# Graph attention on one core: layer normalisation by statistics instructions, bias as a 65th row, adjacency converted in unit order six ahead

## The edit

- Normalisation: instead of sum, subtraction, squares (ScalarE), sum of squares and scaling, VectorE takes `bn_stats` and `bn_aggr` per tile; ScalarE applies scale and shift for the first two quarters, VectorE for the last two.
- The bias becomes row 64 of the projection's weights, against a row of ones in the turned h, so `Wh` holds it; the addition to X on GpSimd goes.
- Of the 11 parameter loads six are issued from ScalarE's queue instead of SyncE's.
- ScalarE copies the sign bias `vc` block by block in the prologue; VectorE's two `vc`/`nvc` instructions are for layers 1 and 2 only. The first two groups of signs are made inside the prologue's loop, the third just behind it. The second batch of u is turned, copied and stored right after the projections.
- Conversion goes in the order in which layer 0 uses the units, all of one block and then all of the next, 6 units ahead instead of 14. The join takes place only when the second block of a pair is converted. ScalarE converts 4 of 16 units from the seventh on.

```diff
-AHEAD = 14
-ACT_LATE = 2
+AHEAD = 6
+ACT_LATE = 1
+JOIN_LATE = 2
+SIGNS_AT, FIRST_SIGNS = (7, 8), 3
...
         def group_of(i):
-            return i // 16, i % 2, i % 16 // 2
+            return i // 16, i // NG % 2, i % NG
         def by_act(i):
-            return i % 4 == 2
+            return i >= AHEAD and i % 16 in (2, 6, 8, 12)
...
+            sp.dma_start(rhs[C:C + 1, 0, 0:C], bias0[0:1, :]).then_inc(params_in, 16)
...
-                        h = turned_h(layer, pair, u)[:, i * P:(i + 1) * P]
-                        last = pe.matmul(bank(k, 1 + i // 2)[:, at + cols.start:at + cols.stop], h, rhs[0:C, 0, cols], start=True, stop=True)
+                        h = hT_first[:, 2 * pair + u, i * P:(i + 1) * P]
+                        last = pe.matmul(bank(k, 1 + i // 2)[:, at + cols.start:at + cols.stop], h, rhs[0:C + 1, 0, cols], start=True, stop=True)
...
-                if layer == 0:
-                    pool.wait_ge(params_in, 16 * 11)
-                    pool.tensor_tensor(X[:, :, :], X[:, :, :], all_tiles(bias_sb), ALU.add).then_inc(x_biased, 1)
...
+            def normalise(n):                                        # ScalarE, quarters 0 and 1
+                act.wait_ge(shift_ready, n + 1)
+                for t in range(quarter(n).start, quarter(n).stop):
+                    last = act.activation(H[:, t, :], X[:, t, :], ACT.Identity, scale=small[:, 2, t:t + 1], bias=small[:, 3, t:t + 1])
+                last.then_inc(h_ready, NB // QUARTERS)
...
+                if b in SIGNS_AT:
+                    act.wait_ge(u_in[0], 16)
+                    group_signs(0, 0, SIGNS_AT.index(b), 0)
...
+            def moments(n):                                          # VectorE
+                t = range(quarter(n).start, quarter(n).stop)
+                dve.wait_ge(x_in[n], 16)
+                for i in t:
+                    last = dve.bn_stats(first_stats[:, i, :], X[:, i, :])
+                link(last)
+                for i in t:
+                    last = dve.bn_aggr(first_mv[:, i, :], first_stats[:, i, :])
+                last.then_inc(var_ready, 1)
...
             for m in range(EARLY + 2):
                 if m < EARLY:
                     q_of(0, m, m, m + 1)
-                if m == 1:
-                    copy_u(0, 0)
-                prep_bits(2 * m)
+                if m + 1 < AHEAD:
+                    convert(m + 1)
                 if 0 <= m - 1 < EARLY:
                     product(0, m - 1)
-                prep_bits(2 * m + 1)
...
-                dve.tensor_scalar(vc[:, :], vu[:, :, 0], cc[:, layer:layer + 1], None, ALU.add)
-                dve.tensor_scalar(nvc[:, :], vu[:, :, 0], cc[:, layer:layer + 1], -1.0, ALU.add, ALU.mult).then_inc(vc_ready, 1)
+                if layer:
+                    dve.tensor_scalar(vc[:, :], vu[:, :, 0], cc[:, layer:layer + 1], None, ALU.add)
+                    dve.tensor_scalar(nvc[:, :], vu[:, :, 0], cc[:, layer:layer + 1], -1.0, ALU.add, ALU.mult).then_inc(vc_ready, 1)
...
                         i = b * NG + g + AHEAD
-                        if layer == 0 and i % 2 == 0 and AHEAD < i <= NB * NG:
-                            join(i // 2 - 1)
+                        if layer == 0 and i - JOIN_LATE < NB * NG and (i - JOIN_LATE) // NG % 2:
+                            join(i - JOIN_LATE)
                         if layer == 0 and i < NB * NG and not by_act(i):
                             convert(i)
```

More of the change, by code:

```diff
@@ L262, in build @@
         linb_w = prep[0:HID, 512:768].rearrange("p (l c) -> p l c", l=2)
-        def squares(t):
-            return mask[:, 2, :].bitcast(F32)[:, 0:T * C].rearrange("p (t c) -> p t c", t=T)[:, t, :]
-        hT_first = mask[:, 3, :].bitcast(F32)[0:C, 0:N].rearrange("p (b w) -> p b w", b=NB)
+        first_stats = mask[:, 2, :].bitcast(F32)[:, 0:T * 6].rearrange("p (t c) -> p t c", t=T)
+        first_mv = small[:, 0:2, :].rearrange("p k t -> p (k t)").rearrange("p (t c) -> p t c", t=T)
+        hT_first = mask[:, 3, :].bitcast(F32)[0:C + 1, 0:N].rearrange("p (b w) -> p b w", b=NB)
         def made_of(layer, k, half):
@@ L285, in sum_rows @@
         def sum_rows(layer):
-            return P if layer else C
+            return P if layer else C + 1
         def turned_h(layer, pair, u):
@@ L312, in group_of, with acts_up_to @@
         def group_of(i):
-            return i // 16, i % 2, i % 16 // 2
+            return i // 16, i // NG % 2, i % NG
         def by_act(i):
-            return i % 4 == 2
+            return i >= AHEAD and i % 16 in (2, 6, 8, 12)
+        def acts_up_to(i):
+            return sum(by_act(k) for k in range(i + 1))
         def wait_converted(eng, i):
-            acts = (i + 2) // 4
+            acts = acts_up_to(i)
             if by_act(i):
@@ L327, in wait_all_converted @@
         def wait_all_converted(eng):
-            for i in range(NB * NG - STAGES, NB * NG):
-                if i % 4 > 1:
-                    wait_converted(eng, i)
+            wait_converted(eng, NB * NG - 1)
+            eng.wait_ge(stage_read_act, acts_up_to(NB * NG - 1))
         def u_batch(layer, n):
@@ L382, in _ @@
                 sp.dma_start(X[:, quarter(n), :], x_v[:, quarter(n), :]).then_inc(x_in[n], 16)
-            for c in (slice(0, C), slice(C, P)):
-                sp.dma_start(rhs[c, :, 0:C], w).then_inc(params_in, 16)
-            sp.dma_start(wT_sb[:, :, :], wT).then_inc(params_in, 16)
+            sp.dma_start(rhs[0:C, :, 0:C], w).then_inc(params_in, 16)
+            sp.dma_start(rhs[C:P, 1:LAYERS, 0:C], w[:, 1:LAYERS, :]).then_inc(params_in, 16)
+            sp.dma_start(attn_sb[:, :], attn).then_inc(params_in, 16)
             sp.dma_start(avu[:, 0, :], a0).then_inc(params_in, 16)
[L387 to L393, removed]
+            sp.dma_start(rhs[C:C + 1, 0, 0:C], bias0[0:1, :]).then_inc(params_in, 16)
             for i in range(NB * NG):
@@ L424, in _ @@
             last.then_inc(prep_psum, 1)
-            pe.wait_ge(const_ready, 1)
+            pe.wait_ge(const_ready, 2)
             def turn(layer, pair, u, half=None):
@@ L480, in _ @@
                     turn_u(0, 0)
+            pe.wait_ge(vu_ready, NB)
+            pe.wait_ge(u_copied, 1)
+            turn_u(0, 1)
             for layer in range(LAYERS):
@@ L540, in sums @@
                         if first and not u:
-                            if g == 1:
+                            if g == 1 and layer:
                                 pe.wait_ge(vu_ready, epi(layer, 0, 0))
-                                if not layer:
-                                    pe.wait_ge(u_copied, 1)
                                 turn_u(layer, 1)
@@ L655, in project_out @@
                     act.copy(by_two(layer, tiles(vu, pair, u), half), made[:, :, :, C:C + 2]).then_inc(vu_ready, 1)
+                if layer < 0:
+                    act.copy(by_two(layer, tiles(vc, pair, u).rearrange("p (t o) -> p t o", o=1), half), made[:, :, :, C:C + 1])
+                if layer < 2:
                     act.copy(by_two(layer, tiles(Wh, pair, u), half)[:, :, :, 0:C], made[:, :, :, 0:C]).then_inc(wh_ready, 1)
@@ L669, in fetch, with group_signs @@
                               ).then_inc(u_in[n % URING], 16)
+            def group_signs(pair, u, g, layer):
+                first = isinstance(pair, int) and (pair, u) == (0, 0)
+                if not layer and first:
+                    act.wait_ge(wh_ready, g + 1)
+                if not (first and g < TSLOTS and layer == 0):
+                    act.wait_ge(neg_ready, unit(layer, pair, u, g) - TSLOTS + 1)
+                act.sem_inc(act_passed, 1)
+                s8 = signs[:, g % TSLOTS, :].bitcast(I8)
+                for jj in range((FIRST_TILES if first else ACT_TILES)[layer]):
+                    j = g * GT + jj
+                    last = act.activation(s8[:, jj * BW:(jj + 1) * BW], urow(layer, pair, u), ACT.Sign, bias=vc[:, j:j + 1])
+                last.then_inc(act_signs, 1)
             def exps(layer, col, m0, m1):
@@ L693, in convert, with copy_first_u @@
                 act.wait_ge(adj_in[i % STAGES], 16 * (i // STAGES + 1))
-                act.activation(edges(pair, g).bitcast(I8), stage(i % STAGES), ACT.Sign, bias=half_one[:, :], scale=-1.0
+                if u and pair * NG + g >= 2:
+                    act.wait_ge(edges_ready, pair * NG + g - 1)
+                to = oddbits[:, g % 2, :] if u else edges(pair, g)
+                act.activation(to.bitcast(I8), stage(i % STAGES), ACT.Sign, bias=half_one[:, :], scale=-1.0
                                ).then_inc(stage_read_act, 1)
-            act.wait_ge(cleared, 4)
[L698 to L702, removed]
+            act.dma_start(wT_sb[:, :, :], wT).then_inc(params_in, 16)
+            act.dma_start(lT_sb[:, :, :, :], lT).then_inc(params_in, 16)
+            act.dma_start(linb_sb[:, :], lin_b).then_inc(params_in, 16)
+            act.dma_start(rhs[0:C, :, C + 2:RW], mlp_w).then_inc(params_in, 16)
```

(126 more changed lines are left out.)

14 lines of the change are left out of this document (8 added, 6 removed).

## The computation

```python
h = jnp.maximum(_layernorm(x), 0.0)              # x: 4096 x 64, adj: 4096 x 4096 int32, 0 or 1
# layer 0
wh = h @ weight_w                                # 64 x 64
e = leaky_relu((wh @ a_src)[:, None] + (wh @ a_dst)[None, :], 0.01)
x = x + softmax(where(adj > 0, e, NEG_INF), axis=1) @ wh + bias
h = jnp.maximum(_layernorm(x), 0.0)
# layers 1 and 2, i = 0, 1: Wh = h @ W[i], slope 0.2, mask adj > 0
h = 0.2 * h0 + 0.8 * elu(softmax(where(mask, leaky_relu(u + v.T + c), NEG_INF), axis=1) @ Wh)
x = x + concatenate([h0, h1, h2]) @ mlp_w + mlp_b
```

## The kernel as it stood

| what | value |
|---|---|
| time, median of 3 runs | 740.07 us (739.71 to 741.35) |
| profiled execution: its own time / its span | 739.21 / 737.4 us |
| PE / DVE / ACT / POOL busy over the span | 608.9 / 614.1 / 495.5 / 97.2 us |
| first matrix multiply of layer 0 (L507) starts | 64.06 us |
| `neg` mask, L1133, and `pos` mask, L1113: mean of one | 717 and 721 ns |
| conversion on ScalarE, L694: count, mean of one | 16, 1996 ns |
| adjacency read | 64 transfers of 1 MB |

### One profiled run, no edit

One profiled execution on the slowest core, in us unless ns is written; L12 is line 12 of the kernel. 1 busy time (PEld: TensorE's weight loads), 2 busy tenths in 40 slices (PEclk: granted clock), 3 DMA queues, 4 the chain that ended last, 5 costly groups with the idle time before them and its releaser, 6 DMA issues.

```text
span 737.4 us, 16408 instructions
## 1 busy us (share of the span) xinstructions
PE 608.9 (83%) x6525; PEld 579.3 (79%) x6525; DVE 614.1 (83%) x1353; ACT 495.5 (67%) x879; POOL 97.2 (13%) x81
## 2 busy tenths in 40 slices
PE   2924579997887987576999999988489999999975
PEld 2714578887886976566999999987389999999965
DVE  5787899999999977399878999997499788877783
ACT  2648795997898995087377777783376866768640
POOL 2231511013021121114000111010020000000000
PEclk9999879999999999877999999999789999999999
DMA  6893688886966200000000000000001000000000
GB/s 251 317 406 142 253 288 312 331 326 239 357 267 257 102 3 16 1 1 22 9 17 16 15 7 11 16 1 16 1 2 29 22 24 2 22 24 24 9 1 15
DMA packets 16199, 76.96 MB, mean 104 GB/s; under 512 B 3002, under 2 KB 4346, under 8 KB 7930
## 3 DMA queue, kind: packets, MB, share of 16 engines
q1 hardware_dynamic: 12512, 69.56, 24.7%
q10 hardware_dynamic: 3610, 6.34, 2.9%
HBM read 74.79 MB, written 1.10 MB: 103 GB/s over the span
## 4 chain that ended last, share of the span: by engine, by line
PE 52%; DVE 22%; ACT 9%; issue 8%; POOL 4%; DMA 3%; SPq 1%; DVEq 0%; ACTq 0%; POOLq 0%
PE ps L507 49%; ACT signs L731 7%; DVE room L1133 3%; DMA room<-adj_dram 3%; DVE room L1113 3%; POOL small L574 2%; DVE S L1024 2%; PE ps L462 2%; DVE mask L818 1%; DVE hn L1073 1%; DVE num L1038 1%; DVE S L1029 1%; DVE yf L917 1%; DVE yf L911 1%; POOL Y L586 1%
## 5 line engine op out<-in xcount | busy, mean ns | idle before, releaser
L731 ACT ACTIVATE signs<-U,vc 128x512 int8<-128x512 f32 x640 | 402.5, 712 | 22.6 <-DMA U<-u_rows_dram 6.9
L507 PE MATMUL ps<-Y,room 128*128 128x195 bf16 x4096 | 372.5, 251 | 49.8 <-DVE room L1113 41.6
L507 PEld LDWEIGHTS ps<-Y,room 128*128 128x128 fp8e4 x4096 | 356.9, 99 | 61.5 <-issue 45.1
L1133 DVE SCALAR_TENSOR_TENSOR room<-mask,signs 128x512 uint32<-128x512 uint32 x192 | 137.7, 717 | 26.6 <-issue 23.3
L1113 DVE SCALAR_TENSOR_TENSOR room<-mask,room 128x512 uint32<-128x512 uint32 x192 | 138.5, 721 | 0.9
L507 PE MATMUL ps<-room 128*128 128x195 bf16 x1024 | 97.3, 256 | 9.2 <-DVE room L1113 5.4
L507 PEld LDWEIGHTS ps<-room 128*128 128x128 fp8e4 x1024 | 91.7, 101 | 12.1 <-issue 6.6
L507 PE MATMUL ps<-Yodd,room 128*128 128x195 bf16 x1024 | 91.2, 249 | 7.1 <-DVE room L1113 6.0
L507 PEld LDWEIGHTS ps<-Yodd,room 128*128 128x128 fp8e4 x1024 | 88.4, 98 | 8.4 <-issue 4.9
L1024 DVE TENSOR_REDUCE S<-ps 128x260 f32<-128x780 f32 (+1 forms) x54 | 44.9, 874 | 35.9 <-PE ps L507 35.9
L970 DVE TENSOR_SCALAR signs<-U,nvc 128x512 uint8<-128x512 f32 x128 | 64.8, 506 | 0.0
(11 more groups left out here) (112 smaller groups left out, 427.4 us busy)
## 6 DMA issues: line engine op xcount, KB each, us to landing
room<-adj_dram SPq DMA_DIRECT2D x64, 1024.0 KB, 7.0
U<-u_rows_dram ACTq DMA_DIRECT2D x24, 256.0 KB, 3.2
X<-x_dram SPq DMA_DIRECT2D x4, 256.0 KB, 3.6
out_dram<-X SPq DMA_DIRECT2D x7, 128.0 KB, 3.1
out_dram<-X SPq DMA_DIRECT2D x2, 64.0 KB, 1.9
rhs<-w_dram SPq DMA_DIRECT2D x2, 48.0 KB, 3.5
rhs<-mlp_w_dram SPq DMA_DIRECT2D x2, 48.0 KB, 2.3
signs<-wT_dram SPq DMA_DIRECT2D x1, 48.0 KB, 2.9
```

The costliest lines, as they stand in the source:

```text
L507: last = pe.matmul(bank(u, i)[:, k * PARTS * E1:(k + 1) * PARTS * E1], weights(s, which, jj, i), yhat(layer, j, k), start=(j == 0 and k == ...
L731: last = act.activation(s8[:, jj * BW:(jj + 1) * BW], urow(layer, pair, u), ACT.Sign, bias=vc[:, j:j + 1])
L1133: dve.scalar_tensor_tensor(out=slot(s, 0), in0=edges(pair, g), scalar=bit, in1=signs[:, g % TSLOTS, :], op0=ALU.bitwise_and, op1=ALU.bitwi ...
```

## Measured

Change in run time: -1.5%.

The kernel after takes 729.56 us (median of 4 runs, 728.22 to 730.19) against 740.11 us of the kernel before: a ratio of 0.9852 with a 95% interval of 0.9833 to 0.9871, or 10.5 us less.

What follows compares the result with a forecast made beforehand. Prologue conversions and adjacency waits were to hold the start, VectorE's conversion to set layer 0's pace from 200 to 240 us. Start -12, first block -7, moved work +5 made -14 us: 726 us, range 716 to 736.

Steps and rivals of the forecast that it cites:

- -12 - 7 + 5 us: Layer 0 and prologue: 12 us kept at the start, 7 gained in the first block, 5 lost to moved work; -14 us.
- The start: Prologue: with 6 units converted ahead instead of 14, layer 0's first products start earlier; 12 us of 20 kept.
- the 20.1 us of adjacency waits: Prologue: the chain stands on adjacency transfers for 9.66 and 10.43 us, which should nearly go.
- the statistics instructions and the missing `vc` and `nvc` shift little: Prologue: the new statistics instructions and the dropped vc and nvc change little of the start; no size given.
- The first block: Layer 0's first block: gains about 7 us without the bias addition and VectorE's wait for ScalarE's conversion.
- GpSimd's addition: First block: the 4.62 us bias addition, beside a mask instruction of 4.90 us (mean 0.72), goes; about 4 us back.
- The second reason: First block: VectorE's 4.45 us wait for ScalarE's conversion, ahead of a join not due yet, goes too.
- The work that comes later: Layer 0: 8 units converted later, six or so on VectorE with four joins, about 10 us of work; cost 5 us.
- The work lands in this last stretch, whose slack takes about half: Layer 0, 240 to 280 us: VectorE busy 35.25, TensorE 35.52 us; slack absorbs about half the moved work.
- Joins gather in the odd blocks and are missing in the even ones: Layer 0's blocks: uneven placing of joins between odd and even blocks, which should roughly cancel.
- The slower side: Start gains 3 us, first block 4, moved work costs 10 or more, waits 2 in four odd blocks: 751 us; slower 0.06.

## Afterwards

### Why the prediction was right, and where its terms were not

The forecast was 726 us (716 to 736) and the kernel took 729.56 us, against 740.1. The mechanism held in the main: the prologue stopped waiting for units that aren't needed yet, GpSimd's long addition no longer slowed VectorE, and the moved work came back later. But its sum of -12 - 7 + 5 us is in truth -17.9 - 6.0 + 14.2 us by the traces. The start was undersized by 5.9 us and the work that comes back by 9.2 us, and the two errors nearly cancelled: that the time came out close is in good part luck.

**The main cause.** The lead of the kernel after (how much earlier than before it reaches the same point of layer 0) is built before block 1, and most of it is handed back in block 6. The first product of layer 0 starts at 46.15 instead of 64.06 us, and the first block, from there to the moment at which VectorE begins to take its sums, takes 37.8 instead of 43.8 us. 23.9 us are gained by then and 14.2 us are lost again in the rest of layer 0, 9.0 of them in block 6. Layers 1 and 2 take the same time. The conversions' new order and lead, made alone, started layer 0 12.1 us earlier and changed the time by a ratio of 1.0012 (0.9998 to 1.0026): alone they are a loan. The rest of the change, made alone with the old conversions, moved the start by only 0.5 us but took 7.9 us off (ratio 0.9892, 0.9864 to 0.9921; 4.0 us between the two traced executions), by a first block of 37.0 us and with nothing due in block 6. Leaving out the bias addition alone, in the kernel before, took 5.4 us off. Together the two parts start 17.9 us earlier, 5.3 us more than the sum of the two apart, and their ratio of 0.9852 is below the 0.9904 that the two make when multiplied: the quicker prologue shows fully only when it doesn't wait for conversions.

**The start: estimated 12 us, measured 17.9.** The prediction kept 12 of the 20.1 us of adjacency waits, and the new conversions gave as much alone (12.1). It then wrote that the statistics instructions and the missing `vc` and `nvc` shift little. This step failed: with the conversions out of the way they and the rest of the prologue's rewriting were worth 5.8 us (51.94 to 46.15). Of that, the first turn of h starts 2.2 us earlier (14.95 us with the conversions alone, 12.75 with the whole change), and the two instructions that are gone took 1.1 and 1.2 us on VectorE, with ScalarE's signs waiting 1.68 us for them. How the 5.8 us divide among the parts wasn't tried.

**The first block: estimated 7 us, measured 6.0.** The size is right, but only one of its two reasons is borne out. The first was GpSimd's addition, at about 4 us. Leaving out GpSimd's bias addition of 4.62 us, in the kernel before, brought block 0's sums 4.9 us earlier: a mask instruction beside it fell from 4.98 to 1.62 us, where its kind takes 0.7. It took that kernel to 736.39 us, ratio 0.992 (0.9891 to 0.9949). The Trainium skill's "GPSIMD Engine Reference", section "Specifications", says that GpSimd shares its SBUF interfaces with VectorE, with contention when VectorE's instruction has two SBUF inputs. The trace agrees: the stretched instruction reads two tiles in SBUF. The second reason, the other 3 us, was that VectorE's wait of 4.45 us for ScalarE's conversion would go. With the conversions alone changed it went, and the first block took 44.3 us, no less than the 43.8 before: VectorE then waited 3.04 us for a cast of ScalarE's and had 1.6 us more work. The other part of the change alone, under the old conversions, shortened the block to 37.0 us, 2.0 us below the 39.0 us with the bias addition left out, and that wait to 2.67 us. So what the block gained beyond the bias came with the rest of the rewriting, by which of its parts wasn't tried.

**The work that comes later: estimated 5 us, measured 14.2.** This is the term that failed most, in three ways. With the conversions alone changed 14.7 us were given back, against the kernel before in the same way.

- Its size. Before the first product the old kernel had made 11 conversions and 7 joins on VectorE and the new one 6 conversions and no join, and in all the new kernel makes 49 conversions there instead of 48. That is 6 conversions of 1.22 us and 7 joins of 0.69 us, 12.1 us, where the prediction counted 6 and 4 for 10 us.
- Its absorption. "The work lands in this last stretch, whose slack takes about half" was read from a window of 40 us that mixed the block at issue with the layer's last one. In the block itself VectorE's work rose by 9.9 us, its idle time shrank only from 4.4 to 3.5 us, and the block took 9.0 us longer. That idle time is no store that new work fills: before, 2.4 of the 4.4 us stand ahead of the mask instruction that reads ScalarE's signs and 1.0 ahead of one that waits for GpSimd. ScalarE also gained 4.3 us of work there. With the conversions and joins of the last block's adjacency, most of which fall in block 6, at a quarter of their width on both engines, the block fell from 33.45 to 26.3 us and the kernel to 721.50 us; on VectorE alone to 28.8 and 724.22 us; on ScalarE alone to 32.0 and 728.09 us.
- Its place. "Joins gather in the odd blocks and are missing in the even ones" was wrong. Joins run four units ahead of use, so that four fall in the second half of each even block and four in the first half of each odd one; as a block's sums are taken a little into the next block, there are six between the sums of blocks 5 and 6, and two between those of blocks 4 and 5. The blocks are uneven, but the other way round: blocks 2 and 4 take 30.9 and 32.0 us after, against 27.2 and 28.8 before.

Of the 14.2 us, 0.9 are lost in block 7 and 4.2 in blocks 1 to 5, where VectorE's work is the same (137.4 us before, 137.6 after) and the stretch is longer (139.9 and 144.1 us). So these 4.2 us are idle time and not work. Not all of it need be the new order's: with the old conversions and the rest of the change these blocks took 142.8 us, 2.9 more than before, and VectorE waited there 4.0 us for a small result of GpSimd's. In the waits of that stretch ScalarE waits for a join of VectorE's before it can convert an odd unit, 4.6 us in two waits, which the old order doesn't show, and VectorE's waits ahead of its first mask instruction grow from 1.3 to 3.7 us. That the first causes the second fits but wasn't tried, and the cause of these 4.2 us stays open.

**The slower side.** The prediction named, for 751 us, a start that moves by only 3 us, a first block that gains only 4, moved work that costs its full 10 us or more, and waits that cost another 2 us in each of four odd blocks. Of these only the work came true. The start was off by 15 us, and blocks 1, 3 and 5 took 25.7, 28.0 and 27.6 us after against 25.8, 29.2 and 28.8 before.

### What to carry to other kernels

Work that is taken out of a prologue but must still be done is a loan. Find the stretch in which it will land and ask whether the engine there has time to spare, in a window cut at that stage's own bounds: idle time in which it waits for another engine is no room. Where one part of a change relieves a wait, a second part that was hidden by this wait can become worth more than it is alone (here 5.8 us of earlier start against 0.5), so measure both apart and together. A large elementwise instruction on GpSimd should be folded into something that runs anyway, here a 65th row of a matrix multiply.

### What the runs showed of the hardware

The 65th row cost nothing that the traces show: eight matrix multiplies of the projection took 1.97 us with 64 rows and 1.81 to 1.98 us with 65. One `bn_stats` and one `bn_aggr` per tile are cheap even 32 times: 4.4 and 2.6 us of VectorE's time for 128 x 64 tiles. And VectorE all but stands still beside a large GpSimd instruction with two inputs: a mask instruction of 0.7 us took 4.98 us, about as long as GpSimd's ran (4.62 us), and with only the conversions changed another mask instruction took 4.98 us beside the same addition (5.48 us there).
